# First attention: head-pair loops written out, and the second group's key weight split first in a pair's first slot

**Trace summary.** One profiled execution on the slowest core, in us unless ns is written; L12 is line 12 of the kernel. 1 busy time (PEld: TensorE's weight loads), 2 busy tenths in 40 slices (PEclk: granted clock), 3 DMA queues, 4 the chain that ended last, 5 costly groups with the idle time before them and its releaser, 6 DMA issues. The chain is left out here.

```text
span 1175.2 us, 20479 instructions
## 1 busy us (share of the span) xinstructions
PE 1135.8 (97%) x6634; PEld 952.6 (81%) x6634; DVE 780.6 (66%) x2463; ACT 705.3 (60%) x1646; POOL 410.5 (35%) x342
## 2 busy tenths in 40 slices
PE   7899999999999999999999999999999899999997
PEld 6788888788888888888888778888888677777786
DVE  6866776667776667766677762223336899999775
ACT  6656665556665566666566544543112899999524
POOL 4654554255444445534443513334013210020200
PEclk9999999999999999999999999999999999999999
DMA  6011110111110100110100012222001223321001
GB/s 230 19 40 43 37 32 24 30 28 37 53 29 21 37 32 24 55 27 11 45 19 28 1 37 75 68 78 76 1 18 24 57 70 80 98 53 33 2 1 72
DMA packets 30364, 51.24 MB, mean 44 GB/s; under 512 B 5680, under 2 KB 6576, under 8 KB 30256
## 3 DMA queue, kind: packets, MB, share of 16 engines
q1 hardware_dynamic: 29680, 48.85, 14.7%
q10 hardware_dynamic: 576, 1.05, 0.2%
HBM read 38.35 MB, written 2.10 MB: 34 GB/s over the span
## 5 line engine op out<-in xcount | busy, mean ns | idle before, releaser
L487 POOL TENSOR_TENSOR turned<-turned,sin 128x512 f32<-128x512 f32 x73 | 94.4, 1293 | 310.3 <-ACT turned L347 310.3
L363 ACT ACTIVATE probs<-probs,neg_max 128x256 f32<-128x256 f32 (+1 forms) x256 | 119.8, 473 | 11.3 <-DVE neg_max L580 11.3
L1477 ACT ACTIVATE a_probs<-a_probs,a_neg_max 128x512 f32<-128x512 f32 (+3 forms) x256 | 122.6, 562 | 0.1
L1661 DVE CUSTOM_DVE_ANT_0 a_probs<-bank,a_mask 128x512 f32<-128x512 f32 (+3 forms) x256 | 109.8, 486 | 6.2 <-PE bank L1881 6.1
L490 POOL TENSOR_TENSOR turned<-turned,by_cos 128x512 f32<-128x512 f32 x73 | 101.1, 1385 | 5.7
L96 PE MATMUL bank<-wo_hi,oT_hi 128*128 128x512 f32 x256 | 100.3, 392 | 1.7 <-DVE oT_lo L643 1.7
L734 PE MATMUL bank<-xT_hi,wq_hi 128*128 128x512 f32 x256 | 101.7, 397 | 0.0
L734 PE MATMUL bank<-xT_lo,wq_hi 128*128 128x512 f32 x256 | 100.3, 392 | 0.0
L734 PE MATMUL bank<-xT_hi,wq_lo 128*128 128x512 f32 x256 | 100.0, 391 | 0.0
L96 PE MATMUL bank<-wo_hi,oT_lo 128*128 128x512 f32 x256 | 99.9, 390 | 0.0
L96 PE MATMUL bank<-wo_lo,oT_hi 128*128 128x512 f32 x256 | 99.7, 389 | 0.0
(11 more groups left out here) (234 smaller groups left out, 3155.1 us busy)
## 6 DMA issues: line engine op xcount, KB each, us to landing
staged<-weights SPq DMA_DIRECT2D x70, 256.0 KB, 2.7
f_staged<-weights_f SPq DMA_DIRECT2D x33, 256.0 KB, 2.7
a_q_stack<-a_qT_hi SPq DMA_DIRECT2D x64, 64.0 KB, 2.0
rows<-x_rows SPq DMA_DIRECT2D x2, 1024.0 KB, 7.4
a_k_stack<-a_kT_hi SPq DMA_DIRECT2D x64, 32.0 KB, 2.0
a_q_stack<-a_qT_lo SPq DMA_DIRECT2D x32, 64.0 KB, 2.0
out<-rows SPq DMA_DIRECT2D x8, 256.0 KB, 2.0
a_raw<-weights_qkv SPq DMA_DIRECT2D x4, 384.0 KB, 4.4
```

The costliest lines, as they stand in the source:

```text
L363: act.activation(probs[:, s % 2, h, 0:width], probs[:, s % 2, h, 0:width], ACT.Exp, bias=neg_max[:, s % 2, h:h + 1], scale=SCALE0, accum_o ...
L487: pool.tensor_tensor(at, at, sin[:, :], ALU.mult).then_inc(sin_done, 1)
L1477: act.activation(row_probs(s, qt), row_probs(s, qt), ACT.Exp, bias=neg_max[:, h, qt:qt + 1], scale=-1.0).then_inc(exp_done, 1)
L1661: dve.tensor_tensor_reduce(row_probs(s, qt), ps_s[bank][:, at:at + seen], mask[:, SEQ - seen:SEQ], -SCALE1, HIGHEST, ALU.add, ALU.min, neg ...
```

**Starting point.**

- median of 3 runs: 1176.99 us (1176.84 to 1177.85)
- span of the profiled execution: 1175.2 us
- TensorE matmul busy: 1135.8 us, 97%
- VectorE / ScalarE / GpSimd busy: 780.6 / 705.3 / 410.5 us
- low part of a weight, GpSimd, 128x512: 1.30 us
- high part of a weight, ScalarE: 0.63 us
- instruction fetches over DMA: 108 packets, 1.33 MB (two queues)

**Reference program.**

```python
q = (x @ wq).reshape(B, S, N_Q_HEADS, HEAD_DIM)
k = (x @ wk).reshape(B, S, N_KV_HEADS, HEAD_DIM)
v = (x @ wv).reshape(B, S, N_KV_HEADS, HEAD_DIM)
q = _rope(q, pos); k = _rope(k, pos)
scores = jnp.einsum('bqhgd,bshd->bhgqs', qg, k) * sm_scale
allowed = (j <= i) & (j > i - SLIDING_WINDOW)
attn = jax.nn.softmax(jnp.where(allowed, scores, neg), axis=-1)
out = jnp.einsum('bhgqs,bshd->bqhgd', attn, v).reshape(B, S, N_Q_HEADS * HEAD_DIM)
return out @ wo
...
x = _layernorm(x + _L0_attn_ref(x, ...))
x = _layernorm(x + _L0_ffn_ref(x, ...))
x = _layernorm(x + _L1_attn_ref(x, ...))
x = _layernorm(x + _L1_ffn_ref(x, ...))
```

**Change tried.** On ScalarE, GpSimd, VectorE and TensorE the hardware loop over the first three pairs becomes a Python loop, so the slots of each pair are instructions of their own with constant addresses and wait values; SyncE's loop of weight loads stays. In slot 0 of each pair ScalarE makes the high part of the key weight before it turns the slot's piece, and GpSimd makes the low part before it rotates that piece. The other weights of the slot stay behind.

```diff
@@ ScalarE, slots(i, last) @@
                     for tile in values_in(s, last):
                         high_values(i, tile)
+                    weights = weights_of(s, last)
+                    keys = weights[:1] if s == 0 else []
+                    for w in keys:
+                        split_weight(i, *w)
                     for a in pieces[-1:]:
                         turn(i, a)
-                    for w in weights_of(s, last):
+                    for w in weights[len(keys):]:
                         split_weight(i, *w)
 
-            with act.Fori(0, PAIRS - 1) as i:
+            for i in range(PAIRS - 1):
                 slots(i)
@@ GpSimd @@
+            def low_weight(i, n):
+                _, stage = loads(i, n)
+                pool.wait_ge(weight_hi_done, i * PER_PAIR + HEAD_START + n + 1)
+                pool.tensor_tensor(weight_dest(n, False), staged_as(n, stage), weight_dest(n, True).bitcast(F32),
+                                   ALU.subtract).then_inc(weight_lo_done, 1)
+
             def slots(i, last=False):
                 for s in range(SLOTS):
+                    weights = weights_of(s, last)
+                    keys = weights[:1] if s == 0 else []
+                    for n, *_rest in keys:
+                        low_weight(i, n)
                     for a in pieces_of(s, last):
                         rotate(i, a)
-                    for n, *_rest in weights_of(s, last):
-                        _, stage = loads(i, n)
-                        pool.wait_ge(weight_hi_done, i * PER_PAIR + HEAD_START + n + 1)
-                        pool.tensor_tensor(weight_dest(n, False), staged_as(n, stage), weight_dest(n, True).bitcast(F32),
-                                           ALU.subtract).then_inc(weight_lo_done, 1)
+                    for n, *_rest in weights[len(keys):]:
+                        low_weight(i, n)
@@ GpSimd, VectorE and TensorE alike @@
-            with pool.Fori(0, PAIRS - 1) as i:
+            for i in range(PAIRS - 1):
                 slots(i)
```

More of the change, by code:

```diff
@@ L710, in slots @@
                     add_output(i, s, last)
-            with dve.Fori(0, PAIRS - 1) as i:
+            for i in range(PAIRS - 1):
                 slots(i)
@@ L868, in slots @@
                     project_out(i, s)
-            with pe.Fori(0, PAIRS - 1) as i:
+            for i in range(PAIRS - 1):
                 slots(i)
```

**Forecast.** The prediction took TensorE to bound the first attention. Loop turns 3.4 us, key weight 2.2 us and restarts 0.6 us summed to 6.2 us off 1176.99 us; it forecast 1171.0 us, range 1169.0 to 1174.6.

**After the run.** Change in run time: -0.43%.

| | before | changed |
|---|---|---|
| median | 1177.42 us (1176.84 to 1178.39, 4 runs) | 1171.95 us (1171.90 to 1173.51, 4 runs) |
| span of the profiled execution | 1175.2 us | 1170.4 us |
| instructions | 20479 | 19511 |
| instruction fetches over DMA | 1.33 MB | 1.14 MB |

The ratio is 0.9957, 95% interval 0.9945 to 0.9968: the change saves 0.43%, 5.0 us of the 1176.99 us that the prediction started from. Predicted was 1171.0 us (range 1169.0 to 1174.6), from a sum of 6.2 us off.

The account below looks back on a forecast made before the run.

Parts of the forecast that it names:

- TensorE bounds this stage, so what it waits less is gained in full: First attention: TensorE is the bound, idle nearly all in waits of 3.0 and 1.5 us; its losses delay everything behind.
- The turns of the loop cost 3.4 us, with the restart of TensorE 3.6 us: First attention, two loop turns: TensorE's losses of 1.87 and 1.51 us vanish once VectorE's and TensorE's loops are written out.
- The key weight brings 2.2 us, with the restart 2.6 us: Slot 0 of each pair: splitting the key weight first readies it 3 us ahead, ending TensorE's four waits, 0.57 us each, last shorter.
- Turning the piece later is harmless: Slot 0: turning starts some 0.2 us later, rotation ends 0.3 us later; no score needs it before the third slot.
- The longer program costs nothing at run time: Written-out loops: each executed instruction seems fetched once either way, so no run-time cost was expected.
- The rival: Written-out streams fetch less well, engines stall at many places, 3 us a pair, giving 1180 us; chance of slower 0.05.

**Why the prediction was right, and where one step of it missed.**

**Main cause.** The kernel was limited by TensorE in the first attention, and it became 5.0 us faster because TensorE no longer stalls at the two backward turns of the hardware loop (3.6 us) and waits no more for the key weight in each of the four pairs (1.6 us net). The stall at a turn was VectorE's above all: after the branch back it started nothing for some 3 us, and TensorE waited for its result. With the four loops written out and nothing else changed the kernel took 1173.07 us against 1177.00 us; with the key weight moved alone, the loops kept, it took 1175.17 us.

**TensorE bounds this stage, so what it waits less is gained in full: right.** The trace of the changed kernel is earlier by the sum of the steps at the turns and at the key weights, less 0.4 us that the loading phase came later, and between these steps its distance from the kernel before stays constant within 0.06 us, to the end of the first attention (4.8 us at 682 us).

**The turns of the loop cost 3.4 us, with the restart of TensorE 3.6 us: right in size.** The two turns brought 1.98 and 1.63 us. The kernel before shows VectorE idle for 2.94 and 2.59 us there, for no reason that the profile names; 0.31 us of it is the ordinary wait for ScalarE, which the changed kernel has at the first turn, too. The third boundary between pairs, where the loop of before is left and the code goes straight on, shows no stall and brought nothing (4.50 us ahead of it, 4.49 us behind). Register arithmetic at the top of a pass is not what fills the time. In each engine's own control instructions of the kernel before (duration in ns, first and last start in us) VectorE's compare-and-branch at 214.7 us takes 0.06 us, and its next instruction of any kind is one register instruction at 218.2 us, 3.4 us later (381.4 and 384.5 us at the second turn, 3.1 us). GpSimd, whose pass has some 120 instructions to VectorE's some 510, goes on after 0.3 us:

```profile
L712 DVEq COMPARE_BRANCH  x1: 63/63/63, 214.7 to 214.7; - x1
L712 DVEq FUSED_REGOPS  x1: 63/63/63, 218.2 to 218.2; - x1
...
L521 POOLq COMPARE_BRANCH  x1: 45/45/45, 214.5 to 214.5; - x1
L521 POOLq FUSED_REGOPS  x1: 65/65/65, 214.8 to 214.8; - x1
```

The memory traffic fits with new fetching of instructions at a backward turn. In stretches around the three boundaries of the kernel before (columns: stretch; us, busy us of TensorE, its weight loads, VectorE, ScalarE, GpSimd; clock, DMA share, GB/s) 11 GB/s flow at the two turns and none at the exit:

```profile
214.00:217.00 3.00, 3.00 (x23) 2.68 (x21) 0.69 (x1) 1.23 (x2) 1.73 (x2) 1.00 0.05 11
380.50:383.50 3.00, 3.00 (x23) 2.74 (x22) 0.69 (x1) 1.23 (x2) 1.92 (x2) 1.00 0.04 11
547.00:550.00 3.00, 3.00 (x23) 2.74 (x22) 2.02 (x8) 1.23 (x2) 1.76 (x2) 1.00 0.00 0
```

The first two stretches of the changed kernel, with no weights being loaded in either kernel:

```profile
214.00:217.00 3.00, 3.00 (x23) 2.74 (x22) 2.05 (x9) 1.23 (x2) 1.73 (x2) 1.00 0.00 0
380.50:383.50 3.00, 3.00 (x21) 2.70 (x20) 2.22 (x13) 1.40 (x5) 0.00 (x0) 1.00 0.00 0
```

With VectorE's loop alone written out 8 GB/s are left from 214 to 217 us, so part of the traffic is for the other engines. That the fetch is what VectorE waits for is an inference: from 216.5 to 218.0 us nothing is transferred (0 GB/s), and VectorE starts at 218.28 us; what fills that time is open. The Trainium skill, "Advanced Engine Details and Errata", section "Control Flow Timing", gives a branch about 51 ns and a compare-and-branch about 108 ns; here VectorE's compare-and-branch took 0.06 us in the trace. The 2.6 and 2.9 us measured at the turns are far more than any of these, so a branch's own execution is not what a turn costs here.

**Which engine's loop it was.** The prediction put the stall on VectorE and had both engines' loops vanish with the change. With VectorE's loop alone written out the kernel took 1174.20 us, 2.8 us less and not 3.9 us: VectorE's turn was most of it, and behind it TensorE's own turn (0.66 us between two starts in place of 0.23 us at the second turn) was hidden. The term of 3.4 us counts on both loops going, and stands.

**The key weight brings 2.2 us, with the restart 2.6 us: the step that missed.** The wait did vanish as described, 0.57 us in each of the first three pairs and 0.42 us in the last, and 0.1 us of restart with each. But it brought 1.57 us. The prediction moved the 1.3 us of GpSimd's subtraction ahead and took that place as free because GpSimd had been idle there for 8.85 us. VectorE was not idle: it normalises the probabilities at that moment, and beside GpSimd's subtraction and the multiplication by the sines that follows at once its four operations took 3.29 us and not 1.14 us. The low probabilities of slot 1 then came just too late, and TensorE paid 0.21 to 0.26 us a pair. With GpSimd held back until the normalisation was done, the four operations took 1.14 us, the key weights brought 2.56 us, close to the 2.6 us of the prediction, and the kernel took 1170.95 us.

The Trainium skill, "SBUF — State Buffer", section "SBUF: two separate sides", says that VectorE and GpSimd share one pair of ports as an exclusive lock, which whichever starts first holds for the whole instruction, so that the other blocks; it counts among the VectorE operations that it meets those in a two-port mode. The trace agrees that VectorE is blocked for the whole of a GpSimd instruction: of four normalisations (from SBUF to SBUF) one took 1.46 us beside the subtraction of 1.29 us and one 1.38 us beside the multiplication of 1.35 us, the others 0.34 us. With GpSimd held back the cosine product, which reads a PSUM bank, took its usual 0.69 us beside the same subtraction. Which of the two engines wins is not settled by it: VectorE's first normalisation is recorded 0.02 us ahead of the subtraction (221.46 and 221.48 us), and yet it was the one held up.

**Turning the piece later is harmless: right, though its size was not.** The rotation was to end 0.3 us later. Counted from the copy of the slot's output it ended 1.5 us later (8.75 us behind it and not 7.29 us, in the second pair), as the cosine product waited for the slow normalisations. No score waits for it in any trace; the wait lists of TensorE hold no entry for it.

**The longer program costs nothing at run time: right.** The changed kernel executes 968 instructions fewer and fetches 1.14 MB and not 1.33 MB, and no stall appears inside the written-out passes, which keep their distance from the kernel before within 0.06 us. The rival, engines stalling for instructions at many places for 3 us a pair, did not come true. Writing out even helped slightly: with the loops alone written out TensorE takes up a finished key weight sooner (0.55 us after the last score, in the kernel before 0.69 us).

**What to carry to other kernels.**

A hardware loop around a long body can cost its engine 2 to 3 us at each backward turn, as it cost VectorE here, while GpSimd's short body turned in 0.3 us; it matters only where another engine waits right behind it, so look for idle time put down to "issue" at the first instruction of the body, and write the loop out on the engines that show it, expecting the next engine's smaller turn to come out from behind the first. Before GpSimd work is moved into a gap of GpSimd, look at what VectorE does in that gap: here the normalisations from SBUF to SBUF were held up, and the cosine product, which reads PSUM, was not. A step-by-step comparison of one instruction per slot between two traces gives each cause its tenth of a microsecond, where medians alone could not.

**What the runs showed of the hardware that was not expected.**

- Three engines stop at a turn, and only one shows. In the kernel before, TensorE's branch is recorded with 3.60 and 3.44 us at the two turns and with 0.08 us at the exit, and ScalarE's next instruction came 2.6 and 2.5 us after its branch. But they reach their branches 4.4 and 2.8 us ahead of VectorE, and TensorE's matmuls that were already issued went on meanwhile without a gap. With VectorE's idle time of 2.9 and 2.6 us gone, 0.15 and 0.43 us of TensorE's own showed.

```profile
L870 PEldq COMPARE_BRANCH  x1: 3602/3602/3602, 210.4 to 210.4; - x1
...
L870 PEldq COMPARE_BRANCH  x1: 83/83/83, 543.4 to 543.4; - x1
```

- The low probabilities of the first slot (pair 0) came late in both kernels, and so a lower clock there cost next to nothing. In the kernel before TensorE had waited 2.72 us for the probabilities, ran its scores at the full clock and then waited 1.38 us for the low probabilities. In the changed kernel it had waited 2.73 us, ran its scores at 0.5 of the full clock, the lower of its two levels (1.2 GHz), and had no wait left. The slot's matmuls began 0.42 us later than before, and 0.35 us of that had come with the loading phase.

```profile
49.00:50.00 1.00, 1.00 (x6) 1.00 (x6) 1.00 (x2) 0.48 (x1) 0.92 (x2) 0.50 0.66 172
50.00:51.00 1.00, 1.00 (x7) 1.00 (x6) 0.96 (x3) 0.11 (x1) 1.00 (x1) 0.50 0.45 168
```

(stretches of the changed kernel, columns as above)
